# Four-layer graph network, last layer's dense pass: source blocks taken two at a time

### What is the reference?

```python
xs = x[src]; xd = x[dst]
att = sigmoid(xs @ W_att[:d] + xd @ W_att[d:] + b_att)
messages = (xs @ W_msg + b_msg) * att
aggregated = segment_sum(messages, dst, num_segments=num_nodes)
# then a GRU cell of aggregated and x, and a batch norm
```

### Which lines change?

Steps become double steps: 24 of two source blocks and one of a single block in each pair of destination blocks. The two sigmoids write `gate` interleaved, element by element, so that the two values of a column are neighbours. One VectorE product covers both blocks (512 elements) and reads each column's two counts, which are neighbours in memory, together. TensorE reads its weights from the interleaved tile, every second fp32 value. `gate` still has four buffers, each now twice as large; `weight` has three, placed in three tiles that are idle in this stage. The semaphores count double steps, and the fixed places of the side work are halved.

```diff
--- before.py
+++ after.py
@@ -77,8 +77,9 @@
 PLAN_LATER, PLAN_TILES, PLAN_ROWS, PLAN_REAL, PLAN_KEYS, PLAN_LOW = 5, 6, 12, 13, 20, 21
 L1, L2 = 0, 1
 PAIRS = VB // 2
-STEPS = PAIRS * BLOCKS
-AT_PREP, AT_ATT, AT_SPLIT, AT_FOLD, AT_AGG = 28, 36, (2, 6), (16, 20), (20, 24)
+TWOS = -(-BLOCKS // 2)
+IN_TWO = [min(2, BLOCKS - 2 * h) for h in range(TWOS)]
+AT_PREP, AT_ATT, AT_SPLIT, AT_FOLD, AT_AGG = 14, 18, (1, 3), (8, 10), (10, 12)
 EPS = 1e-5
 FAR = -10000.0
 LOW = -3.0e38
@@ -372,8 +373,8 @@
         c_blk = all_planes[:, 4 * NP_:6 * NP_].bitcast(fp16).rearrange("p (b v k) -> p b v k", b=ABUF, k=BLOCKS)
         real_hotT = rg[:, 1536:1536 + 4 * 2 * P].rearrange("p (b j n) -> p b j n", b=4, j=2)
         att_rep = oh[:, 512:512 + 4 * P].rearrange("p (b n) -> p b n", b=4)
-        gate = scaled[:, 0:2, :].rearrange("p a n -> p (a n)").rearrange("p (b k n) -> p b k n", b=4, k=2)
-        weight = scaled[:, 2:4, :].rearrange("p a n -> p (a n)").rearrange("p (b k n) -> p b k n", b=4, k=2)
+        gate = scaled[:, :, :].rearrange("p b (i n k) -> p b i n k", i=2, k=2)
+        weight = [t.rearrange("p (i n k) -> p i n k", i=2, k=2) for t in (dlT[:, 0:4 * P], dlLT[:, 0:4 * P], idxT[:, 0:4 * P].bitcast(fp32))]
         ps_rows = lambda u: ps[0:VB_COLS[u], u % 4, 0:P]
         ps_agg3 = lambda b: ps[:, 4 + b % 2, 0:P]
         ps_adv = lambda q: ps[:, 6 + q % 2, 0:2 * P]
@@ -541,7 +542,7 @@
                 for u in (2 * q, 2 * q + 1):
                     k = VB_COLS[u] // STRIP
                     if q >= 2:
-                        sp.wait_ge(weighted, BLOCKS * (q - 1))
+                        sp.wait_ge(weighted, TWOS * (q - 1))
                     sp.dma_start(c_blk[:, u % ABUF, 0:VB_COLS[u]].rearrange("p (g r) k -> p g (r k)", r=STRIP), A_d[:, u * SPB:u * SPB + k, :]).then_inc(c_in[u % ABUF], 16)
             for c in range(CHUNKS):
                 await_out(sp, "o3", c)
@@ -1113,7 +1114,7 @@
             def split(u):
 
                 w = VB_COLS[u]
-                dve.wait_ge(pair_done, BLOCKS * (u // 2 + 1))
+                dve.wait_ge(pair_done, TWOS * (u // 2 + 1))
                 if u >= 4:
 
                     dve.wait_ge(folded, u - 3)
@@ -1128,17 +1129,19 @@
 
             prepare(0)
             for q in range(PAIRS + 1):
-                for k in range(BLOCKS if q < PAIRS else AT_SPLIT[1] + 1):
+                for k in range(TWOS if q < PAIRS else AT_SPLIT[1] + 1):
                     if q < PAIRS:
-                        t = q * BLOCKS + k
+                        t = q * TWOS + k
                         if k == 0:
                             for u in (2 * q, 2 * q + 1):
                                 dve.wait_ge(c_in[u % ABUF], 16 * (u // ABUF + 1))
                         dve.wait_ge(gate_ready, t + 1)
-                        if t >= 4:
-
-                            dve.wait_ge(pair_done, t - 3)
-                        dve.tensor_tensor(weight[:, t % 4], gate[:, t % 4], c_blk[:, 2 * q % ABUF:2 * q % ABUF + 2, :, k], ALU.mult).then_inc(weighted, 1)
+                        if t >= 3:
+
+                            dve.wait_ge(pair_done, t - 2)
+                        n = IN_TWO[k]
+                        dve.tensor_tensor(weight[t % 3][:, :, :, 0:n], gate[:, t % 4, :, :, 0:n], c_blk[:, 2 * q % ABUF:2 * q % ABUF + 2, :, 2 * k:2 * k + n],
+                                          ALU.mult).then_inc(weighted, 1)
                     if q and k in AT_SPLIT:
                         split(2 * q - 2 + AT_SPLIT.index(k))
                     if k == AT_PREP and q + 1 < PAIRS:
@@ -1369,15 +1372,18 @@
 
             act.wait_ge(att_ready, 1)
             for q in range(PAIRS + 1):
-                for k in range(BLOCKS if q < PAIRS else AT_AGG[1] + 1):
+                for k in range(TWOS if q < PAIRS else AT_AGG[1] + 1):
                     if q < PAIRS:
-                        t = q * BLOCKS + k
+                        t = q * TWOS + k
                         if k == 0:
                             act.wait_ge(adv_done, q + 1)
                         if t >= 4:
 
                             act.wait_ge(weighted, t - 3)
-                        act.activation(gate[:, t % 4].rearrange("p k n -> p (k n)"), ps_adv(q), ACT.Sigmoid, bias=att[:, k, 0:1]).then_inc(gate_ready, 1)
+                        for j in range(IN_TWO[k]):
+                            last = act.activation(gate[:, t % 4, :, :, j], ps_adv(q).rearrange("p (i n) -> p i n", i=2), ACT.Sigmoid,
+                                                  bias=att[:, 2 * k + j, 0:1])
+                        last.then_inc(gate_ready, 1)
                     if q and k in AT_AGG:
                         b = 2 * q - 3 + AT_AGG.index(k)
                         if 0 <= b < BLOCKS:
@@ -1723,7 +1729,7 @@
 
                 pe.wait_ge(prep_ready, q + 1)
                 if q >= 2:
-                    pe.wait_ge(gate_ready, BLOCKS * (q - 1))
+                    pe.wait_ge(gate_ready, TWOS * (q - 1))
                 for k, u in enumerate((2 * q, 2 * q + 1)):
                     js = [j for j in range(2) if 0 <= u - 1 + j < BLOCKS]
                     for j in js:
@@ -1744,14 +1750,16 @@
 
             att_of(0)
             for q in range(PAIRS + 1):
-                for k in range(BLOCKS if q < PAIRS else AT_FOLD[1] + 1):
+                for k in range(TWOS if q < PAIRS else AT_FOLD[1] + 1):
                     if q < PAIRS:
-                        t = q * BLOCKS + k
+                        t = q * TWOS + k
                         if k == 0 and q >= 2:
                             pe.wait_ge(split_done, 2 * (q - 1))
                         pe.wait_ge(weighted, t + 1)
-                        for i, u in enumerate((2 * q, 2 * q + 1)):
-                            last = pe.matmul(ps_rows(u), weight[:, t % 4, i, 0:VB_COLS[u]], rows_view(3)[:, k, :], start=(k == 0), stop=(k == BLOCKS - 1))
+                        for j in range(IN_TWO[k]):
+                            for i, u in enumerate((2 * q, 2 * q + 1)):
+                                last = pe.matmul(ps_rows(u), weight[t % 3][:, i, 0:VB_COLS[u], j], rows_view(3)[:, 2 * k + j, :],
+                                                 start=(k == 0 and j == 0), stop=(2 * k + j == BLOCKS - 1))
                         last.then_inc(pair_done, 1)
                     if q and k in AT_FOLD:
                         b = 2 * q - 3 + AT_FOLD.index(k)
```

### What does the profiler show before the change?

The page is one execution under the profiler, slowest core; times in us unless marked ns, Lnnn a source line. Parts: engine busy times, 40 slices in busy tenths (PEclk is TensorE's granted clock), DMA queues, the critical chain, the costliest instruction groups (busy, mean ns, idle before and its releaser), DMA issues.

```text
span 6046.1 us, 124489 instructions
## 1 busy us (share of the span) xinstructions
PE 5420.4 (90%) x30792; PEld 3585.9 (59%) x30793; DVE 4231.7 (70%) x11420; ACT 2946.2 (49%) x7039; POOL 1779.5 (29%) x1720
## 2 busy tenths in 40 slices
PE   3677777899999999799999998899999998988898
PEld 2333333688888888433333334677777777777775
DVE  4999999544344333577777778555655556999996
ACT  3566666211111111588888886433333335666664
POOL 1000000000000000266666665577777770000001
PEclk8999999999999999899999998899999999999999
DMA  4333333555555555222222221344444441222220
GB/s 93 103 128 128 127 127 127 189 185 186 177 186 185 201 193 182 66 62 60 60 61 60 61 61 48 87 96 92 97 96 95 97 96 71 90 107 88 103 88 22
DMA packets 424365, 662.48 MB, mean 110 GB/s; under 512 B 114951, under 2 KB 366818, under 8 KB 399071
## 3 DMA queue, kind: packets, MB, share of 16 engines
q1 hardware_dynamic: 345964, 527.79, 27.6%
q0 software_dynamic: 68144, 129.41, 8.6%
q10 hardware_dynamic: 10052, 2.53, 0.2%
HBM read 523.50 MB, written 135.13 MB: 109 GB/s over the span
## 4 chain that ended last, share of the span: by engine, by line
PE 70%; DVE 8%; issue 7%; ACT 5%; POOL 5%; DMA 3%; ACTq 2%; SPq 0%; DVEq 0%; POOLq 0%
PE ps L1556 20%; PE ps L1612 15%; PE ps L1754 7%; PE ps L1540 5%; POOL ring L576 5%; PE ps L1611 5%; DVE scaled L1141 4%; PE ps L1537 3%; PE ps L1673 3%; ACT scaled L1241 3%; PE ps L1682 2%; PE ps L1454 2%; PE ps L1689 2%; DMA ring<-tab_L,idx_now 1%; PE ps L1675 1%
## 5 line engine op out<-in xcount | busy, mean ns | idle before, releaser
L576 POOL DMA_INDIRECT ring<-tab_L,idx_now x1664 | 1691.0, 1016 | 3080.7 <-DMA idx_now<-idxT 2464.3
L1556 PE MATMUL ps<-planes 128*128 128x384 bf16 (+1 forms) x7350 | 1224.8, 328 | 15.1 <-DVE planes L867 11.7
L1556 PEld LDWEIGHTS ps<-planes 128*128 128x128 f16 (+1 forms) x7350 | 1036.3, 142 | 167.6 <-issue 17.4
L1298 ACT ACTIVATE scaled<-onehot,ring 128x128 f32<-128x128 f32 x2912 | 941.0, 390 | 222.9 <-PE ps L1612 114.4
L1612 PE MATMUL ps<-scaled,ring 128*128 128x512 f32 x1664 | 938.2, 646 | 0.0
L854 DVE TENSOR_SCALAR ring<-onehot,planes 128x392 f16<-128x392 f16 x2368 | 930.1, 833 | 0.0
L853 DVE TENSOR_SCALAR ring<-onehot,planes 128x128 f16<-128x128 f16 x2368 | 922.1, 765 | 0.7 <-PE ps L1528 0.7
L959 DVE TENSOR_TENSOR planes<-planes,ps 128x640 f32 x832 | 683.4, 821 | 249.9 <-PE ps L1612 249.8
L1754 PE MATMUL ps<-planes,scaled 128*128 128x128 f32 (+1 forms) x4900 | 757.1, 298 | 89.7 <-DVE scaled L1141 89.5
L1241 ACT ACTIVATE scaled<-ps 128x392 f16 x1184 | 588.5, 497 | 411.3 <-PE ps L1540 309.8
L1141 DVE TENSOR_TENSOR scaled<-scaled,planes 128x256 f32<-128x256 f32 x1225 | 777.0, 732 | 10.7 <-DMA planes<-A_d 7.6
(11 more groups left out here) (259 smaller groups left out, 6315.4 us busy)
## 6 DMA issues: line engine op xcount, KB each, us to landing
planes<-A_d SPq DMA_DIRECT2D x196, 1568.0 KB, 8.2
A_d<-scaled SPq DMA_DIRECT2D x1184, 98.0 KB, 1.7
planes<-rows_d SPq DMA_DIRECT2D x209, 256.0 KB
ring<-tab_L,idx_now POOLq DMA_INDIRECT x1664
real_row<-real_d SPq DMA_DIRECT2D x200, 32.0 KB, 4.0
tab_L<-planes SPq DMA_DIRECT2D x7, 574.0 KB, 3.7
planes<-w_d SPq DMA_DIRECT2D x209, 9.0 KB
x_keep<-planes SPq DMA_DIRECT2D x7, 448.0 KB, 3.0
```

Of the source, the lines that this page charges most:

```text
L576: pool.indirect_dma_start(ring[:, s, 0:width], None, table[:, :], bass.IndirectOffsetOnAxis(idx_now[:, h, s:s + 1], 0)).then_inc(gathered[ ...
L1298: last = act.activation(scaled[:, s % 4, m * P:(m + 1) * P], onehot[:, q % 2, g, :], ACT.Copy, scale=ring[:, s, D + m:D + m + 1])
L1556: last = pe.matmul(ps_agg(u), a_blk[n % ABUF][:, 0:w, k], q_rows[l % 2][:, k].rearrange("p t n -> p (t n)"), start=(k == 0), stop=(k == BL ...
```

### How long did it take before?

| | before |
|---|---|
| time, median of 3 | 6052.65 us |
| the profiled execution's own time | 6047.92 us |
| its span | 6046.1 us |
| TensorE busy | 5420.4 us (90%) |
| TensorE's weight loads busy | 3585.9 us (59%) |
| VectorE busy | 4231.7 us (70%) |
| ScalarE busy | 2946.2 us (49%) |
| chain of work that ended last | PE 70%, DVE 8%, issue 7%, ACT 5%, POOL 5% |

### Faster or slower?

Faster: a run takes 2.7% less time than it did.

The changed kernel took 5881.98 us (median of 8 runs, 5874.39 to 5891.73), the kernel before 6045.15 us on the same occasions (8 runs, 6040.80 to 6055.81). The ratio is 0.9727, with a 95% interval of 0.9716 to 0.9739: faster by 163 us. The granted TensorE clock over the span was 0.968 in both.

A forecast was written before the change was run, and what follows sets the result against it. VectorE bounded the dense pass at 34.5 us a pair; TensorE would bound next: 27.3 + 1.06 + 1.0 = 29.4, plus 0.4, 29.8 us. 25 x 4.7 = 118 us less gave 5935 us, range 5890 to 5985.

The forecast's parts named there:

- VectorE bounds the pass at 34.5 us for a pair of blocks: Dense pass before the change: VectorE sets the pace, 49 products of 0.632 us plus 3.5 us of splits and preparation.
- A double product costs about 0.69 us if a pair of counts costs one distant access: VectorE's 512-element product, priced by contiguous ones; VectorE then needs 20.4 us a pair of blocks, held the likelier case.
- If each count still pays, a double product costs about 1.1 us and the kernel takes about 5955: The less likely case for VectorE's product: counts stay unrelieved and VectorE needs 30.5 us for a pair of blocks.
- TensorE bounds afterwards: Dense pass after the change: TensorE sets the pace, at 29.4 us a pair of blocks before 0.4 us is added.
- TensorE takes 0.558 us for a step's four weight loads, read from 48 loads in 6.70 us without a break: TensorE's backlog pace behind the logits' matmuls, taken as its cost in the dense pass: 49 x 0.558 = 27.3 us a pair.
- The other support, 0.53 us from the logits' matmuls: Pace of similar TensorE matmuls; weight loads at 0.53 would bring 35 us more.
- 0.4 us for the lumps of two steps and the splits: Added to a pair: weights arrive two steps at once, and splits hold VectorE with only two double steps queued.
- 1.06 us for the logits and 1.0 us for the folds: TensorE's other work in a pair of blocks, added to the 27.3 us of weight loads.
- The gain of a pair, times 25: Dense pass: each pair goes from 34.5 to 29.8 us, 25 x 4.7 = 118 us less.
- The strongest rival, that every second fp32 value costs ScalarE another 1.04 ns an element: Sigmoids would take 0.74 us, a pair 36.8 us with copies, the kernel 6110 us; slower had chance 0.04.
- By the two hits alone: From the skill page's two hits in a 16-byte line: VectorE's reads of count pairs run at full rate.

### Why was the prediction right and where it was wrong?

I forecast 5935 us from 6052.65 us, 118 us less; it was 163 us less, 5881.98 us from 6045.15. The direction held, and so did the account of which engine bounds the dense pass before and after; one reading, TensorE's floor, was wrong, and the time fell below the range's low end of 5890. Of the miss of 53 us, 7.5 are the kernel before, whose median over more runs is lower.

The main cause of the gain is the reading of the counts. VectorE was busy without a break in the dense pass, and its product of 256 elements lasted 0.73 us because each fp16 count lay 98 bytes from the last. With single steps kept and the counts merely read contiguously (which takes other counts than the layer needs, but the same amount of work) it lasted 0.42 us and the kernel took 5840.43 us. With double steps kept and each count read by itself, 512 elements lasted 1.28 us and the kernel took 6017.42 us, 27 us less than before; read in pairs they last 0.81 us and it takes 5881.98.

Point by point:

- *VectorE bounds the pass at 34.5 us for a pair of blocks.* Right: 863.6 us for 25 pairs.
- *A double product costs about 0.69 us if a pair of counts costs one distant access.* Nearly: 0.81 us long and issued every 0.72. The fully contiguous product, with everything else as in the change, lasted exactly 0.69, so a distant pair still costs 0.12 us over 256 pairs. Single distant counts cost 1.28 - 0.69 = 0.59 us for 512.
- *If each count still pays, a double product costs about 1.1 us and the kernel takes about 5955.* Priced too low: with each count read by itself the product lasted 1.28 us, one was issued every 1.17 us, and the kernel took 6017.42. The 1.1 set the 0.63 us from one old product to the next against 0.42 us, which is the length of a contiguous one; length against length, it is 0.73 against 0.42. Back to back, a product's length and its spacing differ by about 0.1 us (0.69 us long, issued every 0.60).
- *TensorE bounds afterwards.* Right for most of the pass: its loads are back to back but for the pauses below, and a product shortened by another 0.12 us took only 14 us off the kernel (5868.27 us, a single run), where it would have taken 72 if VectorE set the pace.
- *TensorE takes 0.558 us for a step's four weight loads, read from 48 loads in 6.70 us without a break.* This is the step that failed. The changed kernel runs them at 0.47 us wherever it has a backlog. In the trace of before the group of 48 was two things joined in one line: a short catch-up behind the logits' matmuls, and then VectorE's own pace. The same loads, timeline 5523.5 to 5525.9 us and 5526.0 to 5530.3 us:

```profile
5523.60 2.31 PEld L1754 LDWEIGHTS ps<-planes,scaled 128*128 128x128 f32 x20
```

```profile
5526.01 4.29 PEld L1754 LDWEIGHTS ps<-planes,scaled 128*128 128x128 f32 x28
```

  The first 20 follow each other every (2.31 - 0.19) / 19 = 0.112 us, 0.446 for a step's four. The other 28, seven steps, take 0.64 us a step up to the next load at 5530.47. Within them, 5526.0 to 5526.6 us and 5526.6 to 5527.2 us:

```profile
5526.01 0.52 PEld L1754 LDWEIGHTS ps<-planes,scaled 128*128 128x128 f32 x4
```

```profile
5526.64 0.52 PEld L1754 LDWEIGHTS ps<-planes,scaled 128*128 128x128 f32 x4
```

  Four loads last 0.52 us from the first start to the last end, and the next four start 0.63 us after the first: a pause of 0.11 us in each step, too small for the line to show, and 0.63 is the spacing of the products. So 0.558 was a mean of TensorE's floor and VectorE's pace, not a floor. The other support, 0.53 us from the logits' matmuls, took 1.06 us from the first start of eight to the last end; their loads start 0.90 us before the loads that follow (5522.70 to 5523.60), 0.45 for four:

```profile
5522.70 0.97 PEld L1730 LDWEIGHTS ps<-ring,onehot 128*128 128x128 f32 x8
```

  The term was 27.3 us for a pair; it measured 196 loads x 0.118 = 23.1 us.
- *0.4 us for the lumps of two steps and the splits.* Too small. The pauses named in the timeline add up to 0.83 + 0.78 + 0.21 + 0.68 = 2.5 us for a pair, and from start to start the loads there come 0.91 + 0.86 + 0.29 + 0.77 = 2.8 us later than after 0.94, since a pause is counted from the end of a load that would have overlapped the next. Moving the splits from double steps 1 and 3 to 2 and 8 took away the second and brought the kernel 22 to 25 us, so that one came from VectorE having too few products ahead; the first only shrank, to 0.62 us. The preparation's pauses weren't tested. The trace shows that just before them ScalarE, in order, waits 3.02 us for TensorE's fold, and VectorE then idles 1.45 us for sigmoids.
- *1.06 us for the logits and 1.0 us for the folds.* Nearly: the changed kernel's loads are put off by 0.90 us and 2 x 0.40 us.
- *The gain of a pair, times 25.* The last pair gained only 1.4 us, from 38.0 to 36.6: with 56 columns in its second block, TensorE already set the pace through most of it before, at 0.78 us a step. The other 24 gained 6.9 us each and take 27.6 us.

The sum of a pair with the measured terms is 23.1 + 0.9 + 0.8 + 2.8 = 27.6 us, which is what it measures. The two errors had opposite signs, 4.2 us too much for the floor and 2.4 us too little for the pauses, and the first was larger; that the forecast missed by no more than it did is in part luck.

- *The strongest rival, that every second fp32 value costs ScalarE another 1.04 ns an element.* Did not come: the interleaved sigmoid lasted 0.513 us, the one of before 0.474, and ScalarE is busy 145 of 200 us.

The Trainium skill, page SBUF — State Buffer, section Specifications (TRN2), says that full bandwidth needs two hits or more in a 16-byte line, and that each cross to a new line pays a penalty. On the main point the traces agree: 256 more elements in already touched pairs raised the product from 0.73 to 0.81 us. By the two hits alone, as the prediction took it, the pairs should run at full rate; they lasted 0.81 us against 0.69 contiguous, and weight loads of every second fp32 value, also two to a line, followed each other every 0.118 us against 0.112. There the measurement decides. Both excesses go the way of the penalty for a new line, as both read more lines than their contiguous twins, and one pair in eight, 98 bytes from the last, lies across two lines; no run separates the two.

### What carries over to other kernels?

When an elementwise product takes visibly longer than a contiguous one of its size, look at the address step of its smallest operand, even if it is the fp16 one: reading two neighbours for each distant address took most of the penalty away here (0.47 of 0.59 us), and reading them contiguously all of it; what it costs to bring the counts into such a layout was not measured. Compare lengths with lengths and spacings with spacings. The floor of the next engine must be read where it has a backlog, over a stretch so short that the present bound's pace can't enter; check the start-to-start time against the bounding engine's period, because "no idle" in a grouped line can hide a pause of 0.1 us in each step. And once the bound moves, side work on the supplying engine can become a pause of the new bound when too little finished work stands ahead of it: one such pause of 0.78 us went away when the split was moved to a later step.

### What did the runs show of the hardware?

- The same VectorE product, by how the fp16 operand is read: 256 elements contiguous 0.42 us, 98 bytes apart 0.73; 512 elements contiguous 0.69, in pairs 98 bytes apart 0.81, singly 98 bytes apart 1.28. A distant single fp16 value cost (1.28 - 0.69) / 512 = 1.15 ns more than a contiguous one, a distant pair (0.81 - 0.69) / 256 = 0.47 ns.
- fp32 weight loads with their matmuls of 128 columns follow each other every 0.112 us when the weights are contiguous and every 0.118 us when every second fp32 value is read, both at the full granted clock. In double steps with the two blocks one behind the other in the tiles, so that the weights are contiguous, eight took 0.89 us against 0.94. Over 49 steps and 25 pairs 0.024 us a step is 29 us, an estimate of what the interleaved layout gives back on the engine that is now the bound. It was not run by itself; of the two kernels with contiguous counts, the one with double steps and interleaved weights took 28 us more (5868.27 against 5840.43) than the one with single steps and contiguous weights.
